# A graph network's adjacency scatter: each scatter step waits for three times as much merging

### What does this kernel compute?

```python
edge_index = jnp.stack([src, dst])
edge_index_t = jnp.stack([src, dst], axis=1)
h = jnp.maximum(_layernorm(x, axis=-1), 0.0)
x = x + _L0_gnn_ref(h, edge_index_t, ...)      # segment_sum of messages over dst, GRU, twice
h = jnp.maximum(_layernorm(x, axis=-1), 0.0)
x = x + _L1_gnn_ref(h, edge_index, edge_weight, L1_gnn_W, L1_gnn_b)
h = jnp.maximum(_layernorm(x, axis=-1), 0.0)
x = x + _L2_gnn_ref(h, ..., src, dst)          # softmax over the edges of a node
h = jnp.maximum(_layernorm(x, axis=-1), 0.0)
x = x + _L3_gnn_ref(h, src, dst, ...)
return x
```

### What was edited?

The wait of the first-tile transfers on `summed` asks for step `3 * (w // 4) + 1` (at most all 98) instead of step `w // 4 + 1`. Nothing else is changed.

```diff
                     for w in windows(u):
                         if w % 4 == 0 or w == windows(u)[0]:
-                            pool.wait_ge(summed, w // 4 + 1)
+                            pool.wait_ge(summed, min(NP, 3 * (w // 4) + 1))
                         issue(0, u, w)
```

### What did one profiled run look like?

The page is one execution under the profiler, slowest core; times in us unless marked ns, Lnnn a source line. Parts: engine busy times, 40 slices in busy tenths (PEclk is TensorE's granted clock), DMA queues, the critical chain, the costliest instruction groups (busy, mean ns, idle before and its releaser), DMA issues.

```text
span 2825.5 us, 37099 instructions
## 1 busy us (share of the span) xinstructions
PE 2057.9 (73%) x11354; PEld 1269.4 (45%) x11508; DVE 1716.3 (61%) x2705; ACT 1014.3 (36%) x1883; POOL 1626.3 (58%) x1664
## 2 busy tenths in 40 slices
PE   3775102664416437899899699999999998998798
PEld 1222101222203325455445467666666666666454
DVE  7998702222203213544344399999999999999633
ACT  0000001322102110122111377777777777777500
POOL 1777777777777772110001577777777777777100
PEclk7555555776757657999999799999999999999799
DMA  9998997995527457333686599999999999999253
GB/s 384 375 366 314 367 361 258 396 366 197 185 83 291 131 194 205 120 118 117 227 268 227 152 295 315 312 311 309 309 308 308 305 312 308 311 305 293 73 175 120
DMA packets 511172, 732.57 MB, mean 259 GB/s; under 512 B 70774, under 2 KB 366641, under 8 KB 511076
## 3 DMA queue, kind: packets, MB, share of 16 engines
q1 hardware_dynamic: 439512, 617.11, 65.2%
q0 software_dynamic: 65680, 109.05, 13.2%
q10 hardware_dynamic: 5884, 5.21, 0.6%
HBM read 402.27 MB, written 328.90 MB: 259 GB/s over the span
## 4 chain that ended last, share of the span: by engine, by line
POOL 36%; PE 29%; issue 15%; DMA 12%; DVE 6%; ACT 2%; SPq 0%; POOLq 0%; ACTq 0%; another core or an unknown queue 0%; DVEq 0%
POOL adj_d L637 24%; POOL G L627 11%; DMA G<-tab_sv,src_e 8%; PE PS L1002 5%; PE PS L1011 5%; PE PS L715 3%; PE PS L1032 2%; PE PS L1027 2%; PE PS L1057 2%; PE PS L855 2%; PE PS L1026 1%; DVE V L1768 1%; DMA adj_d<-D,place 1%; DMA G<-adj_d 1%; DVE V L1767 1%
## 5 line engine op out<-in xcount | busy, mean ns | idle before, releaser
L637 POOL DMA_INDIRECT adj_d<-D,place x782 | 783.8, 1002 | 292.6 <-issue 235.4
L627 POOL DMA_INDIRECT G<-tab_sv,src_e x784 | 758.6, 968 | 239.8 <-issue 222.7
L1026 PE MATMUL PS<-ident,G 128*128 128x128 f32 x784 | 219.4, 280 | 91.2 <-DMA G<-tab_sv,src_e 86.8
L1027 PE MATMUL PS<-VT 128*128 128x128 f32 x1568 | 274.8, 277 | 0.0
L2103 DVE TENSOR_TENSOR_SCAN RB<-mring,RB,PS 128x512 f32<-128x512 bf16 x196 | 249.5, 1273 | 17.3 <-PE PS L1032 13.4
L2083 DVE TENSOR_TENSOR_SCAN HTx<-PS,HTx,D 128x512 f32<-128x512 f32 x196 | 250.4, 1277 | 0.1
L2088 DVE TENSOR_TENSOR_SCAN ST<-PS,ST,M 128x512 f32<-128x512 f32 x196 | 250.4, 1277 | 0.0
L1027 PEld LDWEIGHTS PS<-VT 128*128 128x128 f32 x1568 | 243.7, 196 | 0.0
L876 PE MATMUL PS<-OSF,AH 128*128 128x512 bf16 (+2 forms) x226 | 76.3, 429 | 207.3 <-DVE OSF L2049 206.2
L1469 ACT ACTIVATE X<-G 128x512 f32<-128x512 f32 (+1 forms) x151 | 99.0, 665 | 354.3 <-DMA G<-adj_d 354.3
L678 POOL DMA_INDIRECT run_d<-AH,head_i x25 | 24.0, 960 | 342.8 <-ACT AH L1574 337.3
(11 more groups left out here) (423 smaller groups left out, 4230.6 us busy)
## 6 DMA issues: line engine op xcount, KB each, us to landing
frac_d<-OSF SPq DMA_DIRECT2D x196, 512.0 KB, 6.7
adj_d<-RB SPq DMA_DIRECT2D x7, 12800.0 KB, 75.1
G<-adj_d SPq DMA_DIRECT2D x161, 512.0 KB, 6.3
run_d<-RB SPq DMA_DIRECT2D x4, 12992.0 KB
VT<-run_d SPq DMA_DIRECT2D x196, 256.0 KB
wts_d<-X SPq DMA_DIRECT2D x149, 256.0 KB, 6.5
mring<-cut_d SPq DMA_DIRECT2D x196, 128.0 KB
HTx<-seg_d SPq DMA_DIRECT2D x196, 128.0 KB
```

Source lines behind the costliest of these rows:

```text
L627: pool.indirect_dma_start(dest, None, table, bass.IndirectOffsetOnAxis(ap=idx, axis=0)).then_inc(done, 16)
L637: pool.indirect_dma_start(adj_d, bass.IndirectOffsetOnAxis(ap=place[:, 2 * w + k:2 * w + k + 1], axis=0), pay[:, w, k, :], None).then_inc( ...
L1026: nc.tensor.matmul(o, G[:, h, k, 0:F], ident[:, :], is_transpose=True, start=k == 0, stop=False, skip_group_check=True)
L1027: last = nc.tensor.matmul(o, GZ[:, h, k, :], HM[:, q, k * P:(k + 1) * P], start=False, stop=False, skip_group_check=True)
```

### How fast was the old version?

| | before |
|---|---|
| median of 3 runs | 2827.3 us (2826.22 to 2830.44) |
| profiled execution | 2827.26 us, span 2825.5 us |
| GpSimd (POOL) busy | 1626.3 us, 58% |
| VectorE (DVE) busy | 1716.3 us, 61% |
| TensorE (PE) busy | 2057.9 us, 73% |
| ScalarE (ACT) busy | 1014.3 us, 36% |
| DMA | 732.57 MB, mean 259 GB/s |
| chain that ended last, by engine | POOL 36%, PE 29%, issue 15%, DMA 12%, DVE 6%, ACT 2% |

### What happened to the run time?

New time over old: 1.0051, so slower.

| | before | after |
|---|---|---|
| median of 8 runs each | 2827.69 us (2824.67 to 2830.44) | 2842.93 us (2835.0 to 2846.54) |
| ratio, 95% interval | | 1.0051 (1.004 to 1.0062) |
| profiled execution | 2827.26 us, span 2825.5 us | 2842.42 us, span 2840.7 us |

The change makes the kernel 15.2 us, 0.5%, slower. Both traces hold 37099 instructions. The timeline of POOL (start, duration, instruction, idle time before it in brackets), against the earlier trace rows: windows 7, 8, 12 and 16.

A forecast was written before the change was run, and what follows sets the result against it. The prediction took GpSimd's scatter, not merging, to bound the kernel where the change acts. Window 16 going out 15.1 us later gave 2827.3 + 15.1, about 2842.4 us; it expected 2842.5 us, between 2836 and 2847.

The forecast's parts named there:

- GpSimd's scatter bounds the kernel here, not merging.: GpSimd's L637 from about 82 us to the last scatter issue: idle time before window 16 should be felt at the end.
- Window 8 goes out at 89.7, window 12 at 95, window 16 at 100.9 us.: Scatter windows would wait for merging steps 7, 10 and 13, putting window 16 15.1 us later than 85.77.
- After window 16 no wait binds.: Later scatter: four windows cost GpSimd about 10 us, merging's three steps for them 5.7 us, so the lead only grows.
- Merging keeps its pace.: Merging stays as it is: step 5 published at 85.34, step 13 at 100.47 us, 1.89 us per step.
- The pace of the scatter stays, and the shift passes whole to the last landing and to the end.: Number and pace of scatters stay; the 15.1 us shift passes whole to the last landing and the pass waiting for it.
- The way to no change, that later scatters or the tail win the shift back,: Scatters clear of VectorE's weight work and fills, or the tail, win back most; time near 2829 us; no chance given.

### Why was the prediction right?

Main cause: the end of the kernel hangs on GpSimd's 782 scatter issues, which send the edges out window by window (two tiles of 128 edges) and run one behind the other, almost without a wait, from about 59 to 1081 us. Before a window goes out, its merging step (four windows summed by TensorE and VectorE) must be published. The tripled wait of window 8 asks for merging step 7, which lies behind the 22 us that merging pauses after step 4. GpSimd stands idle for 18.5 us there, window 16 goes out 15.2 us later (100.99 instead of 85.77), and the kernel ends 15.2 us later (2842.93 instead of 2827.69).

- **GpSimd's scatter bounds the kernel here, not merging.** Right. With all scatters held back by 24 merging steps, window 16 was 58.8 us late, the last issue 59.2 us, and the time rose by 57.8 us (2885.69 us). The delay at the head came out at the end, within 2 us. The reading that this was drawn from was not right: it had the profile's chain on GpSimd from about 82 us, but the chain runs through VectorE's merging up to 168.65 us. There it takes a merging step for the releaser of window 48, whose own step had been out for 68 us (100.47 against 169.08). Taken at its word, the chain would have given GpSimd slack at windows 8 to 16; the runs show that it had none.
- **Window 8 goes out at 89.7, window 12 at 95, window 16 at 100.9 us.** Right: 89.64, 95.31 and 100.99. The 17.8 us that window 8 is late shrink to 15.2 at window 16, by two things that the sum took in because it went by absolute times and not by idle times: before, issues in the pause were stretched to 2.46 us by VectorE's weight work and window 16 had a wait of 1.13 us of its own; both fall away when GpSimd stands still there, and two waits of 0.93 us come in.
- **After window 16 no wait binds.** Right. With the tripled waits kept from window 26 on alone the kernel took 2827.36 us, ratio 0.9995 (0.9984 to 1.0005). With window 8 alone waiting for step 7 it took 2840.08 us, 12.2 us more than the kernel before; by the traces that one wait is worth about 14 us at window 16, which lies within the interval of the times (7.1 to 15.0 us).
- **Merging keeps its pace.** Right: step 13 at 100.56 against 100.47 us, the last of the 98 steps is published at 259.6 us in both traces.
- **The pace of the scatter stays, and the shift passes whole to the last landing and to the end.** Right at the end (15.2 us), not on the way: the last issue is 17.12 us late and its landing ends 17.8 us late (1114.88 against 1097.11). The 1.9 us gained between window 16 and the last issue are stretched issues, which took 764.4 instead of 762.4 us there; VectorE's long instructions keep roughly their times and meet other issues. Behind the scatter the shift is 20.5 us around 1240 us, 18.2 at 1584, 17.4 at 2622 and 15.2 at the end; what takes the 5 us back is open. Forecast and result agree to 0.1 us (15.1 and 15.2) by luck, since the interval of the shift is 11.3 to 17.5 us.
- **The way to no change, that later scatters or the tail win the shift back,** did not happen, neither at 15 us nor at 58.

What makes the lead expensive is a pause that lies between the wait and its step while GpSimd is already there, not the factor. With all the tripled waits and the pause moved behind merging step 32 the kernel took 2828.42 us (ratio 0.9996, 0.9984 to 1.0008). With the pause behind step 16 it took 2836.85 us, because window 24 then needed step 19 and stood 9.76 us across the pause, which had also grown from 22.3 to 26.9 us; I had expected 2829 us of that run, having worked out the waits only up to window 16.

The Trainium skill, "SBUF — State Buffer", section "Who interferes with whom", says that a VectorE instruction with two SBUF inputs contends with a GpSimd instruction that reads SBUF, and that one with at most one SBUF input outside the two-port modes does not. The traces agree, if the issue of an indirect transfer counts as an instruction that reads SBUF: beside a VectorE instruction of 3.49 us with two SBUF inputs issues took 4.03 and 3.22 us; while merging keeps VectorE busy for 139.67 of 140 us with compares of PSUM against SBUF, they took 0.96. The issues of 2.46 us in the pause do not part the causes, as VectorE alternates there between subtractions of two SBUF tiles (1.75 us) and casts (0.95 us), and each of these issues ends about 0.12 us behind a cast. The same section of the Trainium skill reports that `tensor_tensor` was seen not to stall a DMA; for the indirect transfers here the measured 4.03 us decides, and it does.

### What carries over to other kernels?

A wait that asks a producer for a lead costs the consumer whatever the producer still needs up to that step, pauses included: write down the producer's times step by step and look for the consumer's wait that crosses its longest gap, for all waits and not only the first. Where the consumer is the bottleneck and runs slower than the producer (here 10 us against 5.7 us for four windows), only early waits and early pauses can bind, and the consumer's delay passes to the end, here within a few us. Do not take an engine to have slack because the profile's chain passes it by: where a release falls into a gap that stands before every instruction, look up which step the wait asked for and when that was out. Work the shift out from absolute start times, for idle time at one place can swallow stretched instructions and waits that were there before.

### What did the runs show of the hardware?

How long an indirect transfer's issue on GpSimd takes depends on which instruction VectorE runs beside it. In the kernel before, VectorE:

```profile
319.49 3.49 DVE L1746 TENSOR_REDUCE mean<-X 128x25 f32<-128x3200 f32 x1
323.01 0.33 DVE L1747 TENSOR_SCALAR mean<-mean 128x25 f32<-128x25 f32 x1
323.37 3.49 DVE L1748 TENSOR_TENSOR AH<-X,mean 128x3200 f32<-128x3200 f32 x1
326.89 3.49 DVE L1749 TENSOR_TENSOR AH<-AH 128x3200 f32<-128x3200 f32 x1
```

and GpSimd:

```profile
321.13 0.96 POOL L637 DMA_INDIRECT adj_d<-D,place  x1 [0.30 <-issue]
322.40 0.95 POOL L637 DMA_INDIRECT adj_d<-D,place  x1 [0.30 <-issue]
323.66 4.03 POOL L637 DMA_INDIRECT adj_d<-D,place  x1 [0.30 <-issue]
328.00 3.22 POOL L637 DMA_INDIRECT adj_d<-D,place  x1 [0.30 <-issue]
```

An issue begun 0.29 us into the first TENSOR_TENSOR ends at 327.69, 0.83 us after that instruction (326.86); one begun at 328.00, inside the second, ends at 331.22, 0.84 us after it (330.38). Both last about as long as the rest of VectorE's instruction and most of a plain issue of 0.96 us, as if the issue were held until VectorE was done. The issues at 321.13 and 322.40, beside the TENSOR_REDUCE of the same length, took 0.96 and 0.95 us. The trace after has the same 1.6 us earlier: an issue at 322.02, 0.29 us into the TENSOR_TENSOR at 321.73, took 4.03 us and ended 0.83 us after it.

It seems to work the other way as well: the TENSOR_SCALAR of 128x25 took 0.33 us and ended at 323.34, as the issue at 322.40 did (323.35), while one of the same shape at 333.94 took 0.18 us.
